# A new loop order for a fused decoder layer: adjacent score sets, adjacent value sets, other PSUM banks, no filler matmuls

**Profiler page.** How to read it: one execution, slowest core, us unless ns; L and a number is a source line. 1 busy time by engine, 2 the same in 40 slices (tenths; PEclk the granted TensorE clock), 3 DMA queues, 4 the chain that set the end, 5 groups by cost and what they waited for, 6 DMA issues and landing times.

```text
span 436.5 us, 19222 instructions
## 1 busy us (share of the span) xinstructions
PE 406.6 (93%) x7099; PEld 300.5 (69%) x7099; DVE 341.6 (78%) x1640; ACT 266.6 (61%) x603; POOL 253.7 (58%) x372
## 2 busy tenths in 40 slices
PE   8889999999999999999999999999888999999960
PEld 7656677767677776777776767776566688888850
DVE  6356777888888888888888888888876487878772
ACT  4455677776677777677777667777456333444430
POOL 6333345676656666655666665558465057667753
PEclk9999999999999999999999999999998999999995
DMA  4900000101100101101110113000012333344100
GB/s 118 317 15 16 14 16 16 39 28 35 34 26 27 41 28 33 36 27 28 33 33 29 33 34 102 25 3 23 21 32 81 98 94 114 104 121 132 36 22 19
DMA packets 25859, 22.74 MB, mean 52 GB/s; under 512 B 3623, under 2 KB 21090, under 8 KB 25766
## 3 DMA queue, kind: packets, MB, share of 16 engines
q1 hardware_dynamic: 23430, 17.30, 13.4%
q0 software_dynamic: 2336, 4.20, 3.0%
HBM read 12.46 MB, written 9.58 MB: 51 GB/s over the span
## 4 chain that ended last, share of the span: by engine, by line
issue 31%; PE 27%; POOL 23%; ACT 8%; DVE 7%; DMA 1%; POOLq 1%; SPq 0%; DVEq 0%; ACTq 0%
PE banks L1032 8%; ACT arena L1241 8%; POOL expert_in L497 5%; POOL x L470 5%; POOL x L488 4%; PE banks L700 4%; POOL rs L464 3%; PE banks L650 3%; POOL xb L447 2%; PE banks L635 2%; DVE mx L1414 2%; POOL x1b L475 2%; PE banks L662 1%; PE banks L642 1%; PE banks L863 1%
## 5 line engine op out<-in xcount | busy, mean ns | idle before, releaser
L1414 DVE TENSOR_REDUCE mx<-banks 128x8 f32<-128x1024 f32 x64 | 77.9, 1218 | 30.9 <-PE banks L650 30.9
L1057 ACT ACTIVATE arena<-banks 128x1024 f32<-128x1024 f32 x64 | 62.0, 1021 | 37.8 <-PE banks L650 37.8
L464 POOL TENSOR_TENSOR rs<-ve,minus_half 128x1 f32<-128x1 f32 x32 | 18.2, 570 | 88.7 <-DVE ve L1382 88.5
L700 PE MATMUL banks<-arena,V 128*32 128x128 f32 x2048 | 69.4, 276 | 0.2 <-ACT arena L1087 0.2
L1087 ACT ACTIVATE arena<-banks 128x1024 f32<-128x1024 f32 x64 | 62.2, 1021 | 5.0 <-PE banks L642 3.8
L1241 ACT ACTIVATE arena<-banks,b1T 128x321 f32<-128x321 f32 x64 | 33.8, 528 | 44.1 <-PE banks L1012 43.4
L700 PEld LDWEIGHTS banks<-arena,V 128*32 128x32 f32 x2048 | 51.9, 109 | 10.3 <-issue 5.9
L575 POOL DMA_INDIRECT out_x<-ot,idx x40 | 40.2, 1004 | 23.1 <-DVE ot L1857 14.7
L497 POOL DMA_INDIRECT expert_in<-x,sidx x32 | 35.1, 1096 | 10.8 <-issue 4.8
L635 PEld LDWEIGHTS banks<-ident,y 128*128 128x128 f32 x64 | 8.9, 139 | 44.2 <-ACT yx L1099 22.0
L1032 PE MATMUL banks<-w_sb,arena 128*128 128x128 f32 x320 | 38.1, 278 | 0.0
(11 more groups left out here) (207 smaller groups left out, 996.0 us busy)
## 6 DMA issues: line engine op xcount, KB each, us to landing
w_sb<-in_L_ffn_W SPq DMA_DIRECT2D x16, 256.0 KB, 3.2
EB<-expert_in SPq DMA_DIRECT2D x9, 325.0 KB, 3.9
expert_in<-zeros SPq DMA_DIRECT2D x10, 266.5 KB, 3.4
X<-in_x SPq DMA_DIRECT2D x32, 64.0 KB, 2.0
C<-in_ctx SPq DMA_DIRECT2D x32, 64.0 KB, 2.7
out_x<-fb SPq DMA_DIRECT2D x32, 64.0 KB, 1.5
out_x<-ot,idx POOLq DMA_INDIRECT x40, 2.2
b2b<-in_L_ffn_b SPq DMA_DIRECT2D x1, 512.0 KB
```

The costliest lines, as they stand in the source:

```text
L700: mm = pe.matmul(bank(name)[VW * s:VW * (s + 1), half * P:(half + 1) * P], V[:, h, :], scored[:, h // NA, h % NA, :], start=q == 0, stop=q ...
L1057: nc.scalar.activation(A1[b % 2][:, 2 * half:2 * half + 2].rearrange("p j a t -> p j (a t)"), pair("s1", half), ACT.Relu).then_inc(s1_out[ ...
L1414: v.tensor_reduce(mx[b % 2][:, 8 * half:8 * half + 8].rearrange("p (j a) -> p j a", a=NA), pair("s2", half).rearrange("p j (a t) -> p j a ...
```

**Timings so far.**

- time, median of 3 runs: 434.06 us (433.93 to 434.14)
- the profiled execution: 438.32 us, span 436.5 us
- TensorE busy: 406.6 us (93%)
- VectorE / ScalarE / GpSimd busy: 341.6 / 266.6 / 253.7 us
- granted TensorE clock, mean of the span: 0.985
- granted clock from 330 to 352 us / 418 us to the end: 0.92 / 0.74
- filler matmuls in the first steps / in the last ones: 42 instructions / 24 instructions

**Task.**

```python
x = layernorm(x + attn(x))        # linear attention, 16 heads of 8: relu features, causal
x = layernorm(x + xattn(x, ctx))  # softmax attention over ctx, |query - key| <= 64
x = layernorm(x + ffn(x))         # 8 experts, top 1, capacity 641, 128 -> 512 -> 128, gelu

# attn:  num = cumsum(k v) . q;  den = cumsum(k) . q;  out = (num / den) @ out_w.T + out_b
# xattn: y = softmax(q k / sqrt(8), within the window) v;  y @ W_proj.T + b_proj
# ffn:   top1 = argmax(softmax(x @ wg)); rank in the expert by cumsum over the tokens;
#        y[slot] = gelu(x W1 + b1) W2 + b2, gated; tokens over the capacity get 0
```

**Patch.** The bank map is new. TensorE's step now has s2t directly before s2, and pv1 directly before pv2; the loop covers fewer steps, and the first and last steps of each engine are written out operation by operation. The lists of VectorE, ScalarE and GpSimd are reordered likewise, some operations standing one step later than before. All filler matmuls of the batch steps are gone, apart from six ahead of the first weights. The operations themselves are the same. The core of the diff:

```diff
-JOBS = [("y1T", 2, (2,)), ("lg", 8, (7,)), ("xT", 0, (0,)), ("o2", 6, (1,)), ("o1", 2, (2,)), ("t2", 4, (7,)),
-        ("qkv", 0, (0,)), ("mxT", 3, (2,)), ("cT", 2, (1,)), ("s2t", 3, (3, 4, 5, 6)), ("rk", 8, (7,)),
-        ("x1T", 2, (1,)), ("pv1", 1, (2,)), ("s2", 2, (3, 4, 0, 1)), ("y2T", 5, (5,)), ("t1", 1, (7,)),
-        ("x2T", 7, (6,)), ("pv2", 3, (2,)), ("s1", 0, (5, 6, 3, 4))]
+JOBS = [("y1T", 2, (0,)), ("lg", 8, (7,)), ("xT", 0, (0,)), ("o2", 6, (6,)), ("o1", 2, (1,)), ("t2", 4, (7,)),
+        ("qkv", 0, (3,)), ("mxT", 3, (2,)), ("cT", 2, (6,)), ("s2t", 3, (0, 1, 4, 5)), ("rk", 8, (7,)),
+        ("x1T", 2, (0,)), ("pv1", 1, (4,)), ("s2", 2, (6, 7, 2, 3)), ("y2T", 5, (3,)), ("t1", 1, (6,)),
+        ("x2T", 7, (5,)), ("pv2", 3, (1,)), ("s1", 0, (4, 5, 1, 2))]
...
# TensorE
-            for n in range(DRAIN):                # DRAIN = 30
-                if n == 1:
-                    pe.wait_ge(wo_done, 1)
-                at(op_y1T, n - 2)
-                at(op_lg, n - 8)
-                at(op_xT, n)
-                if n < 2:
-                    busy(2)
-                if n == 0:
-                    pe.wait_ge(setup_done, 1)
-                at(op_o2, n - 6)
-                at(op_o1, n - 2)
-                at(op_t2, n - 4)
-                at(op_qkv, n)
-                if n == 0:
-                    turn_other_weights()
-                    busy(4)
-                at(op_mxT, n - 3)
-                at(op_cT, n - 2)
-                at(op_s2t, n - 3)
-                at(op_rk, n - 8)
-                if n == 2:
-                    busy(5)
-                at(op_x1T, n - 2)
-                at(op_pv1, n - 1)
-                at(op_s2, n - 2)
-                at(op_y2T, n - 5)
-                if n == 1:
-                    busy(2)
-                at(op_t1, n - 1)
-                at(op_x2T, n - 7)
-                at(op_pv2, n - 3)
-                at(op_s1, n)
...
+            op_xT(0)
+            pe.wait_ge(setup_done, 1)
+            turn_other_weights()
+            op_qkv(0)
+            op_xT(1)
+            op_s1(0)
+            op_qkv(1)
+            op_pv1(0)
...
+            for n in range(7, 27):
+                at(op_s2t, n - 6)
+                at(op_s2, n - 5)
+                at(op_pv1, n - 3)
+                at(op_pv2, n - 6)
+                at(op_rk, n - 9)
+                at(op_x2T, n - 8)
+                at(op_t1, n - 3)
+                at(op_xT, n - 1)
+                at(op_y2T, n - 7)
+                at(op_s1, n - 2)
+                at(op_o2, n - 7)
+                at(op_y1T, n - 3)
+                at(op_lg, n - 8)
+                at(op_qkv, n - 1)
+                at(op_x1T, n - 4)
+                at(op_o1, n - 3)
+                at(op_mxT, n - 5)
+                at(op_t2, n - 6)
+                at(op_cT, n - 4)
+            op_s2t(B - 11)
+            op_s2(B - 10)
...
             op_t2(B - 1)
-            still_busy(4)
             op_y2T(B - 1)
-            op_lg(B - 3)
-            still_busy(1)
...
# ScalarE, in the loop
+                at(op_s1e1, n - 1)
+                at(op_s1e0, n - 1)
+                at(op_mxTe, n - 4)
+                at(op_CE, n - 3)
+                at(op_p1, n - 4)
```

More of the change, by code:

```diff
@@ L499, in op_scatter @@
                                      oob_is_err=False).then_inc(scattered[b % 4], 16)
-            for n in range(DRAIN):
[L502 to L506, removed]
+            op_xb(0)
+            op_v2(0)
+            op_QE(0)
+            op_xb(1)
+            op_QE(1)
+            op_QE(2)
+            op_pow1(0)
+            op_x1(0)
+            op_v2(1)
+            op_x1b(0)
@@ new lines, in _ @@
+            op_xb(2)
+            op_v2(2)
+            op_v2(3)
+            op_QE(3)
+            op_pow1(1)
+            op_x1(1)
+            op_QE(4)
+            op_pow1(2)
+            op_x1(2)
+            op_v2(4)
+            op_xb(3)
+            op_QE(5)
+            op_xb(4)
+            op_x1b(1)
+            for n in range(6, 25):
+                at(op_x1b, n - 4)
+                at(op_v2, n - 1)
+                at(op_pow1, n - 3)
+                at(op_x1, n - 3)
+                at(op_QE, n)
@@ L507, in _ @@
                 at(op_pow2, n - 6)
                 at(op_x2, n - 6)
-                at(op_QE, n)
                 at(op_scatter, n - 8)
-            op_xb(B - 3)
+                at(op_xb, n - 1)
+            op_pow1(B - 10)
+            op_xb(B - 8)
+            op_x1(B - 10)
+            op_x1b(B - 11)
+            op_QE(B - 7)
+            op_pow2(B - 13)
+            op_x1b(B - 10)
+            op_pow1(B - 9)
+            op_x2(B - 13)
+            op_x1(B - 9)
+            op_v2(B - 8)
+            op_pow2(B - 12)
@@ new lines, in _ @@
+            op_xb(B - 7)
+            op_x1b(B - 9)
+            op_QE(B - 6)
+            op_x2(B - 12)
+            op_pow1(B - 8)
+            op_xb(B - 6)
+            op_v2(B - 7)
+            op_x1(B - 8)
+            op_scatter(B - 15)
+            op_x1b(B - 8)
+            op_xb(B - 5)
+            op_QE(B - 5)
+            op_pow2(B - 11)
+            op_xb(B - 4)
+            op_scatter(B - 14)
+            op_x2(B - 11)
+            op_pow1(B - 7)
+            op_xb(B - 3)
+            op_v2(B - 6)
@@ new lines, in _ @@
+            op_x1(B - 7)
+            op_QE(B - 4)
+            op_v2(B - 5)
+            op_pow2(B - 10)
+            op_x1b(B - 7)
+            op_x2(B - 10)
+            op_pow1(B - 6)
+            op_x1(B - 6)
+            op_x1b(B - 6)
+            op_scatter(B - 13)
+            op_QE(B - 3)
+            op_pow2(B - 9)
+            op_x2(B - 9)
+            op_v2(B - 4)
+            op_scatter(B - 12)
+            op_xb(B - 2)
+            op_pow1(B - 5)
+            op_x1(B - 5)
+            op_QE(B - 2)
@@ L632, in claim_one, with still_busy @@
                 last_on[used] = (COPIED[name][j], b + 1)
+            def still_busy(count, used):
+                pe.wait_ge(*last_on[used])
+                for _ in range(count):
+                    pe.matmul(banks[:, used, 0:P], ident[:], ident[:], start=True, stop=True)
             def turned(name, src, rows=P):
@@ L866, in late_rows @@
                     mm.then_inc(t_full, 1)
+            op_xT(0)
[6 more added lines that the diff above has]
+            op_pv1(0)
+            op_xT(2)
+            op_t1(0)
+            op_s1(1)
+            op_y1T(0)
+            op_qkv(2)
+            pe.wait_ge(wo_done, 1)
+            op_cT(0)
+            op_xT(3)
+            op_pv1(1)
+            op_o1(0)
+            op_qkv(3)
@@ new lines, in _ @@
+            op_t1(1)
+            op_s1(2)
+            op_y1T(1)
+            op_x1T(0)
+            op_s2(0)
+            op_o1(1)
+            op_pv1(2)
+            op_t1(2)
+            op_xT(4)
+            op_s1(3)
+            op_y1T(2)
+            op_qkv(4)
+            op_x1T(1)
+            op_cT(1)
+            op_mxT(0)
+            op_o1(2)
+            op_s2t(0)
+            op_s2(1)
+            op_pv1(3)
+            op_pv2(0)
+            op_t1(3)
+            op_xT(5)
+            op_s1(4)
@@ new lines, in _ @@
+            op_s2t(B - 11)
+            op_s2(B - 10)
+            op_pv1(B - 8)
+            op_pv2(B - 11)
+            op_rk(B - 14)
+            op_x2T(B - 13)
+            op_xT(B - 6)
+            op_t1(B - 8)
+            op_y2T(B - 12)
+            op_s1(B - 7)
+            op_lg(B - 13)
+            op_y1T(B - 8)
+            op_o2(B - 12)
+            op_qkv(B - 6)
+            op_x1T(B - 9)
+            op_o1(B - 8)
+            op_cT(B - 9)
+            op_t2(B - 11)
+            op_mxT(B - 10)
@@ new lines, in _ @@
+            op_s2t(B - 10)
+            op_s2(B - 9)
+            op_pv1(B - 7)
+            op_pv2(B - 10)
+            op_rk(B - 13)
+            op_x2T(B - 12)
+            op_t1(B - 7)
+            op_xT(B - 5)
+            op_y2T(B - 11)
+            op_s1(B - 6)
+            op_lg(B - 12)
+            op_y1T(B - 7)
+            op_o2(B - 11)
+            op_qkv(B - 5)
+            op_x1T(B - 8)
+            op_o1(B - 7)
+            op_t2(B - 10)
+            op_cT(B - 8)
+            op_mxT(B - 9)
@@ new lines, in _ @@
+            op_s2t(B - 9)
+            op_s2(B - 8)
+            op_pv1(B - 6)
+            op_pv2(B - 9)
+            op_rk(B - 12)
+            op_x2T(B - 11)
+            op_xT(B - 4)
+            op_t1(B - 6)
+            op_y2T(B - 10)
+            op_s1(B - 5)
+            op_lg(B - 11)
+            op_y1T(B - 6)
+            op_o2(B - 10)
+            op_qkv(B - 4)
+            op_x1T(B - 7)
+            op_o1(B - 6)
+            op_cT(B - 7)
+            op_mxT(B - 8)
+            op_t2(B - 9)
@@ new lines, in _ @@
+            op_s2t(B - 8)
+            op_s2(B - 7)
+            op_pv1(B - 5)
+            op_pv2(B - 8)
+            op_rk(B - 11)
+            op_x2T(B - 10)
+            op_t1(B - 5)
+            op_xT(B - 3)
+            op_y2T(B - 9)
```

(464 more changed lines are left out.)

538 lines of the change are left out of this document (212 added, 326 removed).

**Estimate beforehand.** The prediction took TensorE to bound the 32 batch steps; 0.24 us from fewer tiling changes and 0.1 us from x1's transpose gave 0.34 us a step, 9.5 us over some 28 steps: 434.06 - 9.5 = 424.5 us, range 416 to 434 us.

**Effect.** Run time went up by 0.69%.

The kernel became slower by 0.7%: 437.39 us as the median of 22 runs (434.88 to 441.21), beside 434.12 us for the kernel before on the same chip (22 runs, 433.87 to 436.03). The ratio is 1.0069, 95% interval 1.0049 to 1.0089. The profiled execution after took 437.78 us (span 436.0 us).

A forecast was written before the change was run, and what follows sets the result against it.

The forecast's parts named there:

- VectorE's 8.35 us of work a step: Batch steps: VectorE's work in a 9.43 us step, so a step could shrink to about 8.5 us before VectorE sets it.
- fewer changes between kinds of tiles: TensorE's step: 5 changes of matmul tiling where it had 8, about 0.08 us each, 0.24 us less a step.
- the transpose of x1 no longer held up: TensorE's step: one more step lies between o1 and x1T, which should free about 0.1 us.
- 0.34: Gain in us a step forecast from fewer tiling changes and the earlier-ready transpose of x1 together.
- the copies of ScalarE have to be done in time: New banks: s2's first bank is now cT's, so ScalarE's copies must be done in time; counted as nothing.
- the whole forecast gain of 9.5 us: Batch steps: 0.34 us a step over some 28 steps, taking 434.06 us to 424.5 us.
- 28 steps: Some 28 of the 32 batch steps were to gain 0.34 us each; head and tail were taken as even.
- the removal of the fillers: First and last steps: fillers sit in waits, so removing them was to give nothing by itself.
- The way to a slower kernel that the prediction named: Clock falls at the start and before the experts while bank claims eat the steps' gain: 439 us; slower at 0.20.

**Why the prediction was wrong.**

The main cause: in 18 steps of the loop a small operation of VectorE on 8 columns, cand (it marks the expert with the largest logit), runs into a long one of GpSimd, QE (it spreads the queries over the heads, 1.04 us), and is held up until QE ends: 0.88 us in place of 0.22. Behind it in VectorE's list the last reads of two PSUM banks come late, and TensorE, which bounds the stage, waits for them ahead of the score set s2. With nothing changed but that QE waits until cand is done, the new kernel took 425.56 us in place of 437.39; with cand moved behind those reads, 423.05 us.

- **The prediction took TensorE as the bound and VectorE's 8.35 us of work a step as room enough.** That was right as a sum: with cand moved TensorE is busy for 44.00 of 44 us in the middle of the loop, and the step reaches 8.92 us. But room in a sum doesn't say when an operation of VectorE is done. TensorE's waits in the new order are for single results in VectorE's list.
- **It counted on fewer changes between kinds of tiles, 0.24 us a step, and on the transpose of x1 no longer held up, 0.1 us.** Both terms point the right way, and the second was too small. With cand moved the step fell from 9.43 to 8.92 us, by 0.51 us and not by 0.34. Of that the transpose of x1 is 0.27 us: before, TensorE stood from just behind the rank matmuls (152.08 us) until x1 was there (152.37 us), and in the new order it doesn't. The other 0.24 us is as much as the changes were to bring, but as the net of several rows. The 16 matmuls of minus_head (the end of s2t, which subtracts the maxima) gained 0.11 us, 0.22 in place of 0.33 us, with strips behind them in place of a full-array matmul. The two value sets gained next to nothing there, 2.02 us side by side against 1.02 us for each alone, as their weight loads wait for ScalarE (in the kernel after the change, where TensorE comes to them later, they take 1.89 us). The Trainium skill says, in TensorEngine Tiling (Array Packing), section "Key Properties", that a change of the tiling mode drains TensorE first. The rows of minus_head agree in that a change costs about 0.1 us; the draining itself no run shows.
- **It said of the new banks that the copies of ScalarE have to be done in time, and counted that as nothing.** This is the step that failed. The claims that ended last were not ScalarE's copy of cT at s2's first bank but VectorE's reads at two others that s2 shares in the new map, bank 7 with t2 (read by n2, which divides the values by their sum) and bank 3 with q/k/v (read by v): 18 waits each. They are late because cand, ahead of them in the list, was put where QE runs. In place of nothing this measured 9.65 - 8.98 = 0.67 us a step, 12.1 us over 18 steps, which is more than the whole forecast gain of 9.5 us.
- **It counted 28 steps.** Only 18 steps of the loop pay for the collision; in the last steps, written out in another order, cand meets QE only once more (0.49 us at 252.00 us), and the steps take 8.9 to 9.6 us. The net in the loop is 18 x (9.65 - 9.43) = 4.0 us lost, close to the 3.3 us between the medians; what the last steps gained and what the emptied waits cost lies in the difference, and was not separated to the last microsecond.
- **It took the removal of the fillers as nothing.** For the old order that is wrong: without its fillers the kernel before took 440.57 us in place of 435.33, with the granted clock at its half level for parts of the first and last steps. In the new order the clock did fall to half from 9 to 16 us and from 323 to 334 us, but putting 30 fillers back gave 435.84 us, some 2.5 us less by the ratios and near the edge of what the runs can tell. Nor do missing fillers alone decide on it: in the one profile with QE waiting for cand, without fillers too, the clock was 1.00 from 308 to 334 us. The way to a slower kernel that the prediction named, at a chance of 0.20, put clock and bank claims together, and that was the right pair. It let the claims eat the gain of the steps, 9.5 us, and the clock cost 5 us on top; the runs show 12.1 us and some 2.5 us, and the claims late because of VectorE's list and not of the banks alone.

The runs show that cand ends with QE and that it is short when QE is kept away; what in the chip the two share, they don't show. The Trainium skill names it in SBUF — State Buffer, section "SBUF: two separate sides": VectorE and GpSimd share a pair of SBUF ports as an exclusive lock, and an operation of VectorE that runs in a two-port mode, or that reads two tensors from SBUF while the GpSimd operation reads SBUF too, waits for a GpSimd operation that started first until that one has ended. The traces agree: QE started first (156.19 and 156.37 us), both read two tensors in SBUF, and cand ended at 157.25 us and QE at 157.23. In a version in which cand was only a comparison, with one tensor from SBUF, it was held up too (0.63 us, ending with QE). That agrees with the Trainium skill's VectorE: DVE Perf Modes, section "The perf-mode tier table", where a float32 tensor_scalar within SBUF runs at twice the rate, which by that page takes both read ports; no run shows the mode itself.

**What to carry to other kernels.**

When the lists of several engines are reordered, put them beside each other in time: a VectorE operation that works only on SBUF and starts while a GpSimd operation is running can take as long as the rest of that one, here four times its own length, and everything behind it in VectorE's list comes late. Look for it as one group whose median is far above its least time (132/882/970 ns), with an end that coincides with an operation of GpSimd. And ask of every bank that a matmul set is given anew which operation reads it last and what stands right ahead of that in its engine's list; the sum of the engine's busy time doesn't answer that.

**What was not expected of the hardware.**

- Not every operation of VectorE on SBUF is held up. With cand moved, the statistics of the second norm, st2 (one tensor of 128 columns), took 0.28 us at 158.32 us, in the middle of a QE from 157.94 to 158.98 us, while a comparison of 8 columns with one tensor, in the place of cand, was held up for the rest of QE.
- Matmuls that compute nothing were worth 4 to 5 us in the kernel before (435.33 to 440.57 us without them), although each stands in a wait.
- The kernel after the change scatters more than the one before on the same chip, 434.88 to 441.21 us beside 433.87 to 436.03, and its mean granted clock lay between 0.962 and 0.988 from run to run. Why is open: with fillers put back it scattered as much (433.86 to 440.52 us), and the kernel before without its fillers less (439.49 to 440.61 us).
